# A sandwich of attention and gated FFN: queries and keys projected straight into turned layout, with each unit's operands built by row DMAs and masked products

**Profile.** One profiled execution on the slowest core, in us unless ns is written; L12 is line 12 of the kernel. 1 busy time (PEld: TensorE's weight loads), 2 busy tenths in 40 slices (PEclk: granted clock), 3 DMA queues, 4 the chain that ended last, 5 costly groups with the idle time before them and its releaser, 6 DMA issues.

```text
span 170.2 us, 2919 instructions; the slowest of 8 cores (168.5 to 170.2 us)
## 1 busy us (share of the span) xinstructions
PE 148.4 (87%) x932; PEld 103.6 (61%) x932; DVE 126.3 (74%) x471; ACT 112.7 (66%) x220; POOL 71.2 (42%) x109
## 2 busy tenths in 40 slices
PE   3869978799889999998899987999999999999910
PEld 3739855585535676574574454465488767787900
DVE  4568699989688799795867979549659539468881
ACT  3931465568997989877667566676455497874800
POOL 8348707759711413222125781617662480302020
PEclk9999999969999999999999999999999999999995
DMA  4699202150330422411020000000000000000102
GB/s 122 123 281 336 85 0 62 31 202 6 97 134 2 146 89 62 169 35 31 0 53 12 4 0 0 0 4 0 0 0 0 0 4 0 0 2 0 62 4 65
DMA packets 4384, 9.46 MB, mean 56 GB/s; under 512 B 912, under 2 KB 2320, under 8 KB 4368
## 3 DMA queue, kind: packets, MB, share of 16 engines
q1 hardware_dynamic: 3792, 8.66, 16.5%
q10 hardware_dynamic: 576, 0.59, 1.3%
HBM read 4.01 MB, written 0.52 MB: 27 GB/s over the span
## 4 chain that ended last, share of the span: by engine, by line
PE 49%; DVE 18%; ACT 17%; issue 8%; POOL 4%; ACTq 1%; POOLq 1%; DVEq 0%
PE banks L616 9%; PE banks L581 8%; PE banks L597 7%; DVE banks L1115 7%; PE banks L648 7%; PE banks L649 6%; PE banks L501 4%; PE banks L495 3%; ACT probs L820 3%; PE banks L523 2%; ACT alone_all L946 2%; DVE work L1172 2%; DVE work L1169 1%; ACT v_sb L944 1%; DVE qrows_all L1177 1%
## 5 line engine op out<-in xcount | busy, mean ns | idle before, releaser
L1115 DVE CUSTOM_DVE_ANT_0 banks<-banks,later 128x128 f32<-128x128 f32 (+3 forms) x128 | 59.4, 518 | 9.4 <-PE banks L581 9.1
L820 ACT ACTIVATE probs<-banks 128x512 f32<-128x512 f32 (+1 forms) x88 | 45.8, 564 | 7.1 <-PE banks L597 6.8
L581 PE MATMUL banks<-alone_all,qT_all 128*128 128x512 f32 (+1 forms) x88 | 39.2, 450 | 3.5 <-DVE rowmax L1115 3.1
L449 POOL TENSOR_SCALAR_AFFINE_SELECT probs<-probs 128x512 f32<-128x512 f32 x32 | 20.3, 636 | 43.6 <-ACT probs L820 43.5
L597 PE MATMUL banks<-qT_exp,alone_all 128*128 128x128 f32 (+3 forms) x128 | 35.2, 335 | 1.2 <-issue 0.7
L581 PEld LDWEIGHTS banks<-alone_all,qT_all 128*128 128x128 f32 x88 | 16.9, 193 | 20.8 <-DVE rowmax L1115 14.1
L597 PEld LDWEIGHTS banks<-qT_exp,alone_all 128*128 128x128 f32 x128 | 23.1, 197 | 5.4 <-ACT probs L820 3.1
L616 PE MATMUL banks<-probs,v_sb 128*32 128x128 f32 (+3 forms) x256 | 22.2, 441 | 0.9 <-POOL probs L449 0.5
L383 POOL TENSOR_TENSOR rstd<-veps,neg_half 128x4 f32<-128x4 f32 x8 | 8.5, 1060 | 27.2 <-DVE veps L1037 27.2
L1115 DVE DVE_READ_ACCUMULATOR2_ANT rowmax<- 128x1 f32 x128 | 18.1, 141 | 0.0
L649 PE MATMUL banks<-alone_all,w_hi 128*128 128x512 f32 (+1 forms) x48 | 16.4, 356 | 0.0
(11 more groups left out here) (126 smaller groups left out, 255.6 us busy)
## 6 DMA issues: line engine op xcount, KB each, us to landing
ffn_f<-ffn_w SPq DMA_DIRECT2D x4, 704.0 KB, 10.0
w_hi<-ffn_f SPq DMA_DIRECT2D x4, 704.0 KB, 3.5
alone_all<-kT_flat SPq DMA_DIRECT2D x28, 64.0 KB, 2.0
out<-x_sb SPq DMA_DIRECT2D x4, 128.0 KB, 1.9
x_sb<-x SPq DMA_DIRECT2D x1, 256.0 KB, 4.6
wqkv<-qkv_w ACTq DMA_DIRECT2D x1, 192.0 KB, 3.2
qkvb<-qkv_b ACTq DMA_DIRECT2D x1, 192.0 KB, 4.4
x_sb<-x ACTq DMA_DIRECT2D x1, 128.0 KB, 2.8
```

The costliest lines, as they stand in the source:

```text
L449: nc.gpsimd.affine_select(out=diag, in_=diag, compare_op=ALU.is_ge, fill=0.0, base=0, pattern=[[0, PER], [1, P]], channel_multiplier=-1).t ...
L581: nc.tensor.matmul(banks[:, BANK_S + n % SRING, 0:len(heads) * nk], qT_max[:, u % 2, qt * P:nk], kT[:, u % KRING, heads[0]:heads[-1] + 1, ...
L820: nc.scalar.activation(probs[:, kt, heads[0]:heads[-1] + 1, 0:nq], banks[:, BANK_E + n % ERING, 0:len(heads) * nq].rearrange("p (h n) -> p ...
L1115: last = nc.vector.tensor_tensor_reduce(score, score, later[:, (TILES - 1 - qt) * P:], 1.0, MASKED, ALU.add, ALU.max, rowmax[:, b, qt, hea ...
```

**Starting point.**

| | us |
|---|---|
| time, median of 3 runs (lowest to highest) | 172.08 (172.06 to 172.3) |
| time of the profiled execution | 171.92 |
| its span, the slowest of 8 cores (all cores 168.5 to 170.2) | 170.2 |
| TensorE busy | 148.4 (87%) |
| VectorE busy | 126.3 (74%) |
| ScalarE busy | 112.7 (66%) |
| GpSimd busy | 71.2 (42%) |
| chain of waits, by engine | TensorE 49%, VectorE 18%, ScalarE 17%, issue 8%, GpSimd 4% |

**Reference program.**

```python
def attn(x, qkv_w, qkv_b, proj_w, proj_b):        # x: (16, 512, 128), 16 heads of 8
    qkv = (x @ qkv_w.T + qkv_b).reshape(b, n, 3, H, HD)
    q, k, v = jnp.transpose(qkv, (2, 0, 3, 1, 4))
    q, k = rope(q), rope(k)       # t * cos + rotate_half(t) * sin, neighbouring pairs
    scores = jnp.einsum('bhid,bhjd->bhij', q, k) * HD ** -0.5
    attn = softmax(jnp.where(causal, -jnp.inf, scores))
    return jnp.einsum('bhij,bhjd->bhid', attn, v).transpose(0, 2, 1, 3).reshape(b, n, d) @ proj_w.T + proj_b

def ffn(x):                       # all weights ternary, with a scale per output
    h = silu(tlin(x, w1)) * tlin(x, w2)           # 128 -> 512
    h = gelu(tlin(h, h1)); h = gelu(tlin(h, h2))  # 512 -> 512, exact gelu
    return tlin(h, w3)                            # 512 -> 128

x = x + layernorm(attn(layernorm(x)))
x = x + layernorm(ffn(layernorm(x)))
```

**Patch.** The weights of queries and keys are multiplied as the stationary operand, so that the result stands with channels on partitions and tokens on columns. A set is 64 query and 64 key channels of one batch, which is two units; there are four sets. The rotation takes the projection and one with neighbouring channels swapped: for set 0 both are matmuls and the rotation runs on VectorE in two halves of 256 tokens; for sets 1 to 3 DMAs swap the rows, and GpSimd rotates all 512 tokens. ScalarE takes the high part, VectorE or GpSimd the low part. Unit 0's rows are gathered by small matmuls with a selection matrix; for units 1 to 7 three DMAs gather the query rows and three the key rows, and four products with a head mask (ScalarE for unit 1, GpSimd for units 2 to 7) write the four lone heads. The transposes of queries and keys are gone. Of the transposes with the maxima those of 8 rows are left, per unit four, copied by ScalarE into the last rows of the same query operand. The score matmuls read 96 or 104 partitions where they read 128. The bias of the values is added by a one-row matmul. The rotation tables are stored by channel (two tables of 128 x 512 numbers where 128 x 128 were loaded), and the second batch's input is loaded and normalised in another order, on GpSimd. The 48 and 10 transposes that kept TensorE busy before unit 0 are left out; the first 28 stay. The main parts of the diff:

```diff
...
 LEAVE_AHEAD = 1
-KRING = 3
+KRING = QRING = 4
+FLAT_RING = 2
+PROJECTED = 4
+SETS = 2 * BATCHES
...
-
-ROPE_STEPS = (0, 0, 17, 21)
-Q_STEPS, K_STEPS = (24, 25, 26, 27), (28, 29, 30, 31)
+ROPE_STEPS = {2: (22, 23, 24, 26), 3: (27, 29, 30, 31)}
+HIGH_STEPS = {2: 24, 3: 30}
+ALONE_STEPS = (1, 5, 7, 8)
+ALONE_STEPS_2 = (7, 8, 9, 9)
...
+NORMED = ("ffn0", "ffn1")
...
-    at = {-1: ["xn0"] + [f"qkv0{t}" for t in range(TILES)] + ["q0", "k0", "copy0"]}
+    at = {}
     def put(step, name):
...
-    put(3, "k1")
+    for step, name in ((5, "xn1"), (7, "set2"), (9, "set3"), (11, "v1")):
+        put(step, name)
...
-    for u in range(1, UNITS):
-        put(STEPS * u - 4, f"q{u}")
-        if u > 1:
-            put(STEPS * u - 10, f"k{u}")
-    put(1, "xn1")
-    for t in range(TILES):
...
     for step, name in ((ON0_STEP, "on0"), (PROJ0_STEP, "proj0"), (FLAG_STEP, "flag"), (XT0_STEP, "xt0")):
         put(step, name)
...
             sp.dma_start(x_sb[:, 0, 0:half], x_in[0][:, 0:half]).then_inc(x_in_sem[0], 16)
+            sp.dma_start(x_sb[:, 1], x_in[1]).then_inc(x_in_sem[1], 16)
             sp.wait_ge(x_in_sem[0], 16 * 2)
...
+            def k_rows(u):
+                n, _, at = unit_rows(u)
+                wait_for_set(n)
+                if u == 1 + FLAT_RING:
+                    sp.wait_ge(alone1_act, 1)
+                elif u > 1 + FLAT_RING:
+                    sp.wait_ge(alone_made, PER * (u - FLAT_RING - 1))
+                for part, source in enumerate((hi, lo, hi)):
+                    sp.dma_start(k_flat[ROWS * part:ROWS * (part + 1), u % FLAT_RING, :].bitcast(F32),
+                                 source[at:at + ROWS, n, :].bitcast(F32)).then_inc(k_in[u % FLAT_RING], 16)
+            def q_rows(u):
+                n, at, _ = unit_rows(u)
+                if u >= QRING:
+                    sp.wait_ge(e_full, STEPS * (u - QRING + 1))
+                for part, source in enumerate((hi, hi, lo)):
+                    sp.dma_start(qT[ROWS * part:ROWS * (part + 1), u % QRING, :].bitcast(F32),
+                                 source[at:at + ROWS, n, :].bitcast(F32)).then_inc(q_in[u % QRING], 16)
+            def swap_pairs(n):
+                main, swapped = raw[:, n - 1, 0, :], raw[:, n - 1, 1, :]
+                for odd in range(2):
+                    sp.dma_start(swapped[odd::2], main[1 - odd::2]).then_inc(swapped_in[n - 1], 16)
+            k_rows(1)
+            sp.wait_ge(set_left, 1)
+            swap_pairs(1)
+            q_rows(1)
+            sp.wait_ge(max_ones, 1)
+            for r in range(1, KRING):
+                sp.dma_start(kT[QK_ROWS:SCORE_ROWS, r].bitcast(F32),
+                             kT[QK_ROWS:SCORE_ROWS, 0].bitcast(F32)).then_inc(max_ones_in, 16)
+            for n in (2, 3):
+                sp.wait_ge(f_empty[f_bank(f"set{n}")], f_uses(f"set{n}"))
+                swap_pairs(n)
+            for u in range(2, UNITS):
+                k_rows(u)
+                q_rows(u)
...
+            def rotate(n, part):
+                main, swapped = raw[:, n - 1, 0, :], raw[:, n - 1, 1, :]
+                if part == 0:
+                    pool.wait_ge(swapped_in[n - 1], 16 * 2)
+                    nc.gpsimd.tensor_tensor(main, main, ropes[:, 0, :], ALU.mult).then_inc(rope_pool, 1)
+                elif part == 1:
+                    nc.gpsimd.tensor_tensor(swapped, swapped, ropes[:, 1, :], ALU.mult).then_inc(rope_pool, 1)
+                elif part == 2:
+                    pool.wait_ge(rope_pool, 3 * n - 1)
+                    nc.gpsimd.tensor_tensor(main, main, swapped, ALU.add).then_inc(rope_pool, 1)
+                else:
+                    pool.wait_ge(hi_later, n)
+                    nc.gpsimd.tensor_tensor(lo[:, n, :], main, hi[:, n, :].bitcast(F32), ALU.subtract).then_inc(lo_later, 1)
+            def keys_alone(u, head):
+                if head == 0:
+                    pool.wait_ge(k_in[u % FLAT_RING], 16 * 3 * ((u + 1) // FLAT_RING))
+                    if u >= KRING:
+                        pool.wait_ge(e_full, STEPS * (u - KRING + 1))
+                nc.gpsimd.tensor_scalar(kT[0:QK_ROWS, u % KRING, head, :], k_flat[0:QK_ROWS, u % FLAT_RING, :].bitcast(F32),
+                                        head_mask[0:QK_ROWS, head:head + 1], None, ALU.mult).then_inc(alone_made, 1)
...
             pool.wait_ge(v_cleared, 1)
             nc.gpsimd.memset(ones_col[:, 1], 1.0).then_inc(consts_made, 1)
+            pool.wait_ge(vb_split, 1)
+            nc.gpsimd.tensor_tensor(vb_parts[:, 1, :], vb[:], vb_parts[:, 0, :].bitcast(F32), ALU.subtract).then_inc(vb_split, 1)
+            for wanted in ropes_in:
+                pool.wait_ge(wanted, 16)
+            for part in range(4):
+                rotate(1, part)
+            pool.wait_ge(head_mask_made, 1)
...
+            def pick_rows(half):
+                tokens = token_halves[half]
+                pe.wait_ge(pick_made, 2)
+                pe.wait_ge(hi_first, half + 1)
+                pe.wait_ge(lo_first, half + 1)
+                if half:
+                    pe.wait_ge(q0_ready, 1)
+                for n, bank in zip((2, 2, 0), PICK_BANKS[half]):
+                    dst = banks[0:QK_ROWS, bank, 0:TOKENS // 2]
+                    nc.tensor.matmul(dst, pick[:, n, :], hi[:, 0, tokens], start=True, stop=False)
+                    nc.tensor.matmul(dst, pick[:, n + 1, :], lo[:, 0, tokens], start=False, stop=True).then_inc(picked, 1)
...
+                elif kind == "set":
+                    pe.wait_ge(f_empty[f_bank("xn1")], f_uses("xn1"))
+                    block = 2 * (int(arg) % 2)
+                    nc.tensor.matmul(bank, wqkv[:, block * P:(block + 1) * P], xnT[:], start=True,
+                                     stop=True).then_inc(f_full[b], 1)
...
+                    pe.wait_ge(max_split, 2 * (int(arg) + 1))
+                    for t in range(TILES):
+                        last = nc.tensor.transpose(bank[0:MAX_ROWS, t * P:(t + 1) * P].bitcast(F32R), max_rows[:, t, :],
+                                                   ident_r[:])
+                    last.then_inc(f_full[b], 1)
...
                 qt, heads = MAX_BANKS[bank]
                 n = STEPS * u + bank
-                if bank == 0:
-
-                    pe.wait_ge(f_empty[f_bank(f"q{u}")], f_uses(f"q{u}"))
-                    if u:
-                        pe.wait_ge(alone_in[u % KRING], alone_count(u))
+                if bank == 0 and u:
+                    pe.wait_ge(q_in[u % QRING], 16 * 3 * (u // QRING + (u % QRING > 0)))
+                    if u == 1:
+                        pe.wait_ge(alone1_act, 1)
                     else:
-                        pe.wait_ge(f_empty[f_bank("k0")], f_uses("k0"))
...
+                        pe.wait_ge(alone_made, PER * (u - 1))
+                elif n in (0, 3):
+                    pe.wait_ge(q0_ready, 1 + n // 3)
+                    pe.wait_ge(alone0_act, 1 + n // 3)
+                    pe.wait_ge(alone0_dve, 1 + n // 3)
+                elif n == 2:
+                    pe.wait_ge(rope_dve, 5)
...
-                if name in WARM:
-                    keep_warm(WARM[name])
-                side(name)
-            keep_warm(WARM_LAST)
+            keep_warm(WARM_FIRST)
+            for half in range(2):
+                pe.wait_ge(xn0_half, half + 1)
+                for n in range(2):
+                    last = nc.tensor.transpose(banks[:, XN0_BANKS[half], n * P:(n + 1) * P], xn[:, 2 * half + n, :], ident[:])
+                last.then_inc(xn0_turned, 1)
+            pe.wait_ge(qk_w_in, 16 * 2)
+            for half, tokens in enumerate(token_halves):
+                pe.wait_ge(xnT0_ready, half + 1)
+                for n, bank in enumerate(FIRST_BANKS[half]):
+                    nc.tensor.matmul(banks[:, bank, 0:TOKENS // 2], wqkv[:, n * P:(n + 1) * P], xnT[:, tokens], start=True,
+                                     stop=True).then_inc(first_full, 1)
+            pe.wait_ge(v_w_in, 16 * 2)
+            pe.wait_ge(rope_dve, 2)
+            nc.tensor.matmul(banks[:, BANK_E + 1], wqkv[:, 2 * P:3 * P], xnT[:], start=True, stop=True).then_inc(set1_full, 1)
+            pick_rows(0)
             for s in range(MAIN_STEPS):
                 step(s)
...
+            def high_first(half):
+                tokens = token_halves[half]
+                act.wait_ge(rope_dve, 3 + 3 * half)
+                nc.scalar.activation(hi[:, 0, tokens], turning[:, 0, tokens], ACT.Copy).then_inc(hi_first, 1)
+            def high_later(n):
+                act.wait_ge(rope_pool, 3 * n)
+                nc.scalar.activation(hi[:, n, :], raw[:, n - 1, 0, :], ACT.Copy).then_inc(hi_later, 1)
+            def first_rows(half):
+                tokens = token_halves[half]
+                act.wait_ge(head_mask_made, 1)
+                act.wait_ge(picked, 3 * half + 2)
+                for head in range(PER // 2, PER):
```

(159 more changed lines are left out.)

356 lines of the change are left out of this document (135 added, 221 removed).

**Outcome.** Change in run time: +17.7%.

The change made the kernel slower: 203.23 us median (201.19 to 204.37) against 172.07 us, a ratio of 1.177 with an interval of 1.167 to 1.188. The prediction was 163.5 us, with a range of 158.5 to 168.5. The profiled execution took 201.19 us; its span is 199.4 us on the slowest core, where it was 170.2 us. In two kernels further down (products cut to 32 tokens, without and with the rotation cut) some cores of nearly every execution had a mean granted clock of 0.77 to 0.80, with longer spans, and there only the cores at 0.89 or more are compared.

The account below looks back on a forecast made before the run. Limits: preparation until the first score at 21.65 us, then 88 steps with TensorE and VectorE alternating as limit, ScalarE joining at 48 to 61 us. 172.1 - 6 - 4 + 1.5 = 163.6 us; predicted 163.5, between 158.5 and 168.5.

Parts of the forecast that it names:

- plus 1: GpSimd, mostly idle: 24 masked products and two rotations, 1.04 us each, can delay diagonal masks and so value matmuls; 1 us added.
- The prediction's own rival: Units 2 to 7: GpSimd's products come late, some 2 us each; with row-DMA latency ends at 173 us; chance of slower 0.05.
- A lower clock, plus 0.5: Gaps that the idle transposes no longer fill: a lower clock after them adds 0.5 us.
- minus 7, counted as 6: Start: a short chain of half-width pieces brings first scores from 21.65 to 14 to 15 us; 6 us counted as gained.
- minus 4: The 88 steps: query and key transposes of units 1 to 7 and about as many ScalarE copies go; 4 us less.
- The end: Feed-forward part at the end: keeps its length, no change counted.

**Why the prediction was wrong: GpSimd's queue was priced at 1 us and cost most of the 31.**

**The main cause.** The change gives GpSimd 24 products of a key operand with a head mask and nine rotation operations over 512 tokens, in the same in-order queue as the diagonal masks, and every unit from 2 to 7 may start only after its four products. The kernel went from 172.07 to 203.23 us. With the products taken from GpSimd and the same rows written by DMAs it took 184.76 us: 18.5 us less, though this kernel waited 5.7 us for its own DMA issues. With the products at the same places in the queue but cut from 512 to 32 tokens, the span was 172.5 to 177.2 us against 195.2 to 202.3 in the change, on the cores whose mean granted clock was 0.89 or more; with the rotation cut as well it was 166.8 to 172.3 us, against 168.1 to 170.9 in the kernel before. So the products on GpSimd are 18.5 to some 24 us of the loss, with the low clock behind their waits, and its rotation 5 to 6.

**The step that failed: "plus 1".** The prediction put 1 us on GpSimd's added work: it saw some 30 us on an engine "mostly idle" and let them only delay the diagonal masks. Three things were wrong in it. First, the load was put too low. A product was taken at 1.04 us, a row of a two-input multiply; it takes 1.56 us, so 24 take 37.3 us. And two rotations were counted where GpSimd does three, 12 operations with the low parts, some 15 us. Second, idle time over the span was taken as room, while the products have only the stretch between their place in the in-order queue, within the unit before, and their unit's first score. There four products (6.2 us), four masks (2.5 us) and, for units 2 and 3, the rotation of the next batch (eight operations of 1.27 us with the low parts) stand in one queue. From 40.0 to 52.0 us and from 54.9 to 69.1 us GpSimd had no idle time of over 0.1 us, while TensorE waited 4.6 and 8.1 us. Ahead of units 5 and 7 it had idle time, and TensorE still waited 3.0 and 3.3 us: the products stood behind masks that waited for ScalarE's exps. Third, a wait for a whole unit's operand was priced as a delay of a mask; but the products gate the first score of a unit, behind which all other engines starve: VectorE's idle time before its maxima rose from 9.4 to 43.4 us. The prediction's own rival, products that come late in every unit and cost 2 us in each, named the right mechanism and ended at 173 us; from unit 1 to unit 6 some 4.7 us a unit were lost.

The Trainium skill, GPSIMD Engine Reference, section 4.1 (Engine selection), sends elementwise work to VectorE and puts GpSimd at about half its speed for two inputs. The trace agrees for the subtraction of 128 x 512: 1,291 ns on GpSimd and 689 ns on VectorE.

**"A lower clock, plus 0.5".** The prediction gave 0.5 us to a lower clock after the gaps. After each of TensorE's waits of 2.4 to 8.1 us ahead of a unit the granted clock stands at half (1.2 of 2.4 GHz) for a while: full at 58 to 62 us in the gap before unit 3, then 0.50 from 64 to 78 us, where a matmul of 0.24 us takes 0.43. Filling the gaps of the start and those ahead of units 2, 3, 5 and 7 with idle transposes brought the mean clock of the cores from between 0.83 and 0.88 to between 0.93 and 0.98, and the time from 203.2 to 196.6 us. So the clock was worth at least 6.7 us, thirteen times what was forecast, and more on some cores: one that had the full clock from 15 to 140 us had a span of 187.4 us, against 195.2 to 202.3 in the change. But the clock follows the waits: even that core stayed some 17 to 19 us above the cores of the kernel before (168.1 to 170.9). The sums don't add up exactly, since taking a wait away also takes the low clock behind it.

The Trainium skill, TensorE: Matmul & The Clock Gate, section "HAM oscillation", describes a kernel in which a wait for data between bursts lets the clock fall, so that each burst begins cold. This trace agrees: the bursts after the gaps of 4.6 and 8.1 us begin at 0.50.

**The start, "minus 7, counted as 6".** The prediction took the first score from 21.65 to 14 or 15 us and counted 6 of these 7 us as gained. It came at 15.17 us, close to the forecast. But the gain was gone 14 steps later: unit 0's maxima were copied at 35.3 us instead of 32.5. The short chain had only moved work behind the first score. TensorE ran at half clock from 18 to 24 us, and ScalarE then had a row of copies (turned inputs, values, the rows of ones with 1.90 us, four masked copies with 2.56 us) that ended at 30.4 us, before which unit 1 could not start, and the transposes of unit 0's maxima stand behind unit 1's first scores in TensorE's queue. With the start's gaps filled the clock held at 1.00 and the copy came at 32.3 us: still nothing won. Counting 6 of 7 us was the error; the gain to be had ended at the second unit's operands.

**The steps, "minus 4".** The prediction counted 4 us for the transposes and copies that go. In the kernel whose key rows are written by DMAs in place of the products, where GpSimd is out of the way by then, it is 29.7 us from the maxima of unit 4 to those of unit 7, against 32.1 before: 2.4 us in three units. At that rate seven units would give 5.6 us (an estimate), so this term is borne out where nothing else holds the units up. In the change itself nothing of it is seen, as the waits outweigh it.

**The end.** The forecast that the feed-forward part keeps its length held: from the copy of the last unit's maxima to the end it is 63.8 us against 64.5.

**What stays open.** The products' length was cut at the same places in the queue, and most of the loss went. The other way round, the full length at other places, was not tried, nor was a faster form of the product. A kernel that has both the key rows and the rotation off GpSimd, with the full computation, was not tried either.

**What to carry to other kernels.**

Price work that moves to a lightly used engine in the stretch in which its result is awaited, not by the share of the span: add up what stands in that engine's queue between the moment its input or buffer is there and the moment its consumer needs it. Add what the pieces ahead in the queue themselves wait for. Here it was 6.2 us of products, 2.5 us of masks and, for each of units 2 and 3, 5.1 us of rotation: 13.8 us for a unit that took some 10.5 us before. And follow an earlier start to the second round of its operands before it is counted as gained.

**What the hardware showed that was not expected.**

A product with a one-column mask operand on GpSimd took 1,556 to 1,567 ns for 96 x 512 in all 24 cases, whatever the other engines did, and 359 ns for 96 x 32: 2.5 ns a column. That is more than any two-input operation of 128 x 512 on GpSimd in the same trace (1,039 to 1,294 ns).

VectorE's four normalising operations of the start took 3.05 us on the slowest core, where GpSimd cleared 128 x 2304 elements from 7.49 us on: one of the four took 2.27 us and ended just after the clearing, where a common one took 0.35 us. On core 0 of the same execution the clearing began at 8.32 us, after all four, and they took 1.12 us, as in the kernel before, where it ran ahead of them. So some 1.9 us go with this overlap; why the one holds up the other is not shown.

```profile
6.53 3.05 DVE L1368 TENSOR_SCALAR xn<-x_sb,meanvar,rstd 128x128 f32<-128x128 f32 x4 [1.15 <-POOL rstd L442]
...
7.49 2.01 POOL L503 MEMSET v_sb<- 128x2304 f32 x1
```

Core 0 of the same execution:

```profile
6.64 1.12 DVE L1368 TENSOR_SCALAR xn<-x_sb,meanvar,rstd 128x128 f32<-128x128 f32 x4 [1.15 <-POOL rstd L442]
...
8.32 2.01 POOL L503 MEMSET v_sb<- 128x2304 f32 x1
```
